# Four transformer layers on one core: the binary weights' signs and scales move between the steps of the first projection, and two feed-forward slabs are loaded there

**Profile.** One profiled execution on the slowest core, in us unless ns is written; L12 is line 12 of the kernel. 1 busy time (PEld: TensorE's weight loads), 2 busy tenths in 40 slices (PEclk: granted clock), 3 DMA queues, 4 the chain that ended last, 5 costly groups with the idle time before them and its releaser, 6 DMA issues.

```text
span 1466.1 us, 20210 instructions
## 1 busy us (share of the span) xinstructions
PE 1113.0 (76%) x7526; PEld 456.1 (31%) x7526; DVE 871.3 (59%) x1773; ACT 577.3 (39%) x785; POOL 320.6 (22%) x514
## 2 busy tenths in 40 slices
PE   2769999895788639746555457878788988898887
PEld 1444444342233314312312111222222233333332
DVE  4212222003666679886888988657758577746663
ACT  2413333000554435126113246574445555434452
POOL 1114444004841102001011043700010032111220
PEclk9869999997899859677776768998879999999999
DMA  3421220003210001100200111411002110210100
GB/s 130 144 87 45 85 65 22 0 0 94 65 29 18 12 1 55 34 6 20 62 13 22 56 53 36 138 29 31 17 27 74 50 32 23 77 54 28 53 18 29
DMA packets 53590, 67.14 MB, mean 46 GB/s; under 512 B 9494, under 2 KB 43412, under 8 KB 53488
## 3 DMA queue, kind: packets, MB, share of 16 engines
q1 hardware_dynamic: 49516, 55.95, 12.5%
q0 software_dynamic: 3984, 9.98, 2.4%
HBM read 46.82 MB, written 18.82 MB: 45 GB/s over the span
## 4 chain that ended last, share of the span: by engine, by line
PE 36%; DVE 31%; ACT 5%; issue 4%; SPq 1%; DMA 1%; ACTq 0%; DVEq 0%
DVE w_mx L1388 13%; PE w_banks L653 10%; PE w_po L1303 9%; PE w_banks L1285 4%; PE w_banks L1257 4%; DVE w_region L1875 3%; PE w_banks L1245 2%; ACT w_pr L1331 2%; DVE w_region L1872 2%; DVE w_region L1853 2%; DVE w_region L1870 2%; PE w_banks L1313 2%; PE w_banks L1539 1%; DVE w_region L1868 1%; DVE w_region L1866 1%
## 5 line engine op out<-in xcount | busy, mean ns | idle before, releaser
L1388 DVE TENSOR_REDUCE w_mx<-w_banks 128x2 f32<-128x1024 f32 (+3 forms) x352 | 377.1, 1087 | 195.6 <-PE w_banks L1257 194.0
L1331 ACT ACTIVATE w_pr<-w_banks 128x1024 f32<-128x1024 f32 (+1 forms) x312 | 315.1, 1013 | 429.3 <-PE w_banks L1285 427.9
L1370 POOL TENSOR_SCALAR_AFFINE_SELECT w_pr<-w_pr 128x512 f32<-128x512 f32 (+1 forms) x184 | 104.7, 569 | 561.5 <-ACT w_pr L1331 561.3
L1285 PE MATMUL w_banks<-w_qs,w_ks 49*128 49x512 f16 (+7 forms) x832 | 137.1, 354 | 91.1 <-DVE w_mx L1388 60.0
L1257 PE MATMUL w_banks<-w_ks,w_qs 48*128 48x512 f16 (+7 forms) x832 | 144.8, 361 | 40.9 <-DVE w_mx L1388 23.1
L1303 PE MATMUL w_po<-w_pr,w_vz 128*17 128x512 f32 (+7 forms) x1152 | 155.1, 565 | 12.7 <-ACT w_ou L1353 12.7
L78 PE MATMUL f_pp<-xt,sl_region 128*128 128x512 f16 x672 | 149.1, 382 | 3.5 <-POOL sl_region L492 3.5
L1245 PE MATMUL w_banks<-mask_half,ident_half 64*128 64x128 bf16 (+1 forms) x768 | 67.0, 254 | 37.2 <-DVE w_mx L1388 16.8
L78 PEld LDWEIGHTS f_pp<-xt,sl_region 128*128 128x128 f16 x672 | 65.1, 98 | 84.8 <-issue 5.6
L466 DVE TENSOR_TENSOR sl_region<-sl_region,f_pp 128x512 f32<-128x512 f32 x28 | 19.3, 688 | 121.3 <-ACT sl_region L481 121.3
L1285 PEld LDWEIGHTS w_banks<-w_qs,w_ks 49*128 49x128 f16 (+1 forms) x832 | 41.8, 99 | 138.9 <-issue 57.5
(11 more groups left out here) (223 smaller groups left out, 1533.6 us busy)
## 6 DMA issues: line engine op xcount, KB each, us to landing
stack_scratch<-sl_region SPq DMA_DIRECT2D x102, 128.0 KB
w_qs<-stack_scratch SPq DMA_DIRECT2D x96, 96.0 KB, 2.3
sl_region<-in_L_gu SPq DMA_DIRECT2D x14, 512.0 KB
w_stage<-in_L_w POOLq DMA_DIRECT2D x36, 128.0 KB, 2.4
sl_region<-in_L_down SPq DMA_DIRECT2D x14, 256.0 KB
stack_scratch<-p_qk SPq DMA_DIRECT2D x24, 128.0 KB
w_ks<-stack_scratch SPq DMA_DIRECT2D x32, 96.0 KB, 2.6
bw_stage<-in_L_w SPq DMA_DIRECT2D x4, 640.0 KB, 6.0
```

The lines of the kernel that those rows point to most:

```text
L1285: mm = pe.matmul(g.banks.pair_at(f)[:, half, at:at + T - q0], g.ks[base:base + self.rows + 1, k_slot, k_place, j * P:(j + 1) * P], g.qs[ba ...
L1331: act.activation(g.probs.at(self.pr_fill[s])[:, :, 0:width], g.banks.pair_at(self.s_fill[s])[:, :, 0:width], ACT.Exp, scale=self.a.scale). ...
L1370: pool.affine_select(out=diagonal, in_=diagonal, compare_op=ALU.is_ge, fill=0.0, base=0, pattern=pattern, channel_multiplier=-1).then_inc( ...
L1388: dve.tensor_reduce(out, g.banks.pair_at(self.m_fill[m])[:, :, 0:heads * keys].rearrange("q h (p k) -> q h p k", k=keys), AX.X, ALU.max).t ...
```

**Old kernel.**

| what | before |
|---|---|
| median of 3 runs | 1462.56 us (1456.24 to 1465.91) |
| the profiled execution's own time | 1467.78 us |
| its span in the profile | 1466.1 us |
| mean granted TensorE clock over the span | 0.868 of full speed |
| busy over the span | PE 76%, DVE 59%, ACT 39%, POOL 22% |
| 60.50 to 65.00 us | PE 3.35 us busy, ACT 3.92, clock 1.00 |
| 65.00 to 71.40 us | PE 0.00 us busy, ACT 6.40, clock 0.50 |
| 71.40 to 87.30 us | PE 15.81 us busy, ACT 0.01, clock 0.56 |
| 87.30 to 94.00 us | PE 0.00 us busy, DVE 1.79, clock 0.88 |
| 94.00 to 102.20 us | PE 2.91 us busy, DVE 3.51, ACT 3.15, POOL 3.23, clock 0.50 |

**Task.**

```python
def bitnet_linear(x, weight, scale_param):                 # layer 2: q, k, v and o
    s = jnp.maximum(jnp.mean(jnp.abs(weight), axis=1), 1e-08)
    binary_w = jnp.sign(weight / s[:, None])
    y = jnp.einsum('bsi,oi->bso', x, binary_w)
    return y * (s * scale_param)[None, None, :]            # nan_to_num left out

def _L0_ffn_ref(x, ...):                                   # layer 0: 512 -> 1792 -> 512, rank 4
    def _anemll_linear(x, w, su, sv):
        w_eff = w * (su @ sv)
        return jnp.einsum('bsh,oh->bso', x, w_eff)
    a = _anemll_linear(x, gate_w, gate_su, gate_sv)
    b = _anemll_linear(x, up_w, up_su, up_sv)
    d = jax.nn.silu(a) * b
    return _anemll_linear(d, down_w, down_su, down_sv)

x = L0_attn_x                                              # 2 x 512 x 512
xn = _layernorm(x)
s = _L0_attn_ref(xn, ...)                                  # 32 heads, 1 kv head, head size 16
g = _silu(_L0_ffn_ref(xn, ...))
x = x + s * g
...
s = _L2_attn_ref(xn, ...)                                  # bitnet_linear for q, k, v, o
```

**Change tried.** The raw weights of layer 2 are brought in during the first normalization, twice: transposed as before (for the signs), and in their natural layout, one output row per partition, as ten tiles of 128 x 512 (a second input array, `L2_natural`). ACT takes a pair of signs behind each of the first four projection steps, and behind each of the ten steps the absolute values of one natural tile, whose sum over the row it accumulates in the same instruction (`accum_out`). PE's sums of absolute values are gone; in their place DVE multiplies the identity by the mean of each of five row tiles, and five fp32 matmuls of 128 x 128 with ones spread those means over all partitions. The first two feed-forward slabs are loaded by SP at the start of the projection; the low-rank slice `svd` is still loaded at the start of the feed-forward phase.

```diff
--- before.py
+++ after.py
@@ -117,7 +117,7 @@
             pool.wait_ge(masked, 5)
 
 
-def norm_and_split(nc, tag, g, weights, x_in=None, small=()):
+def norm_and_split(nc, tag, g, weights, x_in=None, small=(), binary=None):
 
 
     with Phase(nc, tag, "x_here stats aggr var std rstd normed turned hi lo w_hi w_lo small_here "
@@ -137,6 +137,8 @@
                 sp.dma_start(stage, dram).then_inc(here, 16)
             for dst, src in small:
                 sp.dma_start(dst, src).then_inc(small_here, 16)
+            if binary is not None:
+                binary.load(sp)
             if small:
                 sp.wait_ge(small_here, 16 * len(small))
 
@@ -200,26 +202,30 @@
 class BinaryWeights:
 
 
-    def __init__(self, nc, stack, g, a, sign_qkv, sign_o, w_view, cols_src, rows_src):
-        self.nc, self.g, self.w_view, self.cols_src, self.rows_src = nc, g, w_view, cols_src, rows_src
+
+    def __init__(self, nc, stack, g, a, sign_qkv, sign_o, w_view, natural, cols_src, rows_src):
+        self.nc, self.g, self.w_view, self.natural = nc, g, w_view, natural
+        self.cols_src, self.rows_src = cols_src, rows_src
         self.n_qk, self.n_v, self.n_o = a.n_qk, a.n_v, D
+        self.n_col, self.n_row = a.n_qk // P, (a.n_v + D) // P
         self.sign_qkv, self.sign_o = sign_qkv, sign_o
-        self.cols = stack.enter_context(nc.sbuf_tensor("bw_cols", [P, a.n_qk // P], F32))
+        self.cols = stack.enter_context(nc.sbuf_tensor("bw_cols", [P, self.n_col], F32))
         self.rows = stack.enter_context(nc.sbuf_tensor("bw_rows", [P, a.n_v + D], F32))
 
     def __enter__(self):
-
-        nc, nch = self.nc, self.n_qk // P
+        nc, n = self.nc, self.n_col + self.n_row
         self.stack = stack = ExitStack()
-        names = ("w_here", "small_here", "signed", "absd", "col_sum", "row_sum", "part")
-        sems = [nc.alloc_semaphore(f"bw_{n}") for n in names]
+        names = ("w_here", "n_here", "small_here", "signed", "absd", "part", "spread", "row_sum")
+        sems = [nc.alloc_semaphore(f"bw_{name}") for name in names]
         Phase.held += sems
-        self.w_here, self.small_here, self.signed, self.absd, self.col_sum, self.row_sum, self.part = sems
-        self.pc = stack.enter_context(nc.psum_tensor("bw_pc", [P, BANK], F32))
-        self.pr = stack.enter_context(nc.psum_tensor("bw_pr", [P, 2, BANK], F32))
+        (self.w_here, self.n_here, self.small_here, self.signed, self.absd, self.part, self.spread, self.row_sum) = sems
         self.stage = stack.enter_context(nc.sbuf_tensor("bw_stage", [P, KC, self.n_qk + self.n_v + self.n_o], F32))
-        self.cs = stack.enter_context(nc.sbuf_tensor("bw_cs", [P, nch], F32))
+        self.by_row = stack.enter_context(nc.sbuf_tensor("bw_by_row", [P, n, D], F32))
+        self.mean = stack.enter_context(nc.sbuf_tensor("bw_mean", [P, n], F32))
+        self.diagonal = stack.enter_context(nc.sbuf_tensor("bw_diagonal", [P, self.n_row, P], F32))
+        self.cs = stack.enter_context(nc.sbuf_tensor("bw_cs", [P, self.n_col], F32))
         self.rs = stack.enter_context(nc.sbuf_tensor("bw_rs", [P, self.n_v + self.n_o], F32))
+        return self
 
     def __exit__(self, *exc):
         return self.stack.__exit__(*exc)
@@ -227,44 +233,44 @@
     def load(self, sp):
         for c in range(KC):
             sp.dma_start(self.stage[:, c, :], self.w_view[:, c, :]).then_inc(self.w_here, 16)
+        for k in range(0, self.n_col + self.n_row, 5):
+            sp.dma_start(self.by_row[:, k:k + 5, :], self.natural[:, k:k + 5, :]).then_inc(self.n_here, 16)
         sp.dma_start(self.cs[:, :], self.cols_src).then_inc(self.small_here, 16)
         sp.dma_start(self.rs[:, :], self.rows_src.partition_broadcast(P)).then_inc(self.small_here, 16)
 
-    def signs(self, act):
+    def sign(self, act, c):
+        n = self.n_qk + self.n_v
         act.wait_ge(self.w_here, 16 * KC)
-        for c in range(KC):
-            n = self.n_qk + self.n_v
-            act.activation(self.sign_qkv[:, c, :], self.stage[:, c, 0:n], ACT.Sign)
-            act.activation(self.sign_o[:, c, :], self.stage[:, c, n:], ACT.Sign).then_inc(self.signed, 1)
-        for c in range(KC):
-            act.wait_ge(self.signed, c + 1)
-            act.activation(self.stage[:, c, :], self.stage[:, c, :], ACT.Abs).then_inc(self.absd, 1)
+        act.activation(self.sign_qkv[:, c, :], self.stage[:, c, 0:n], ACT.Sign)
+        act.activation(self.sign_o[:, c, :], self.stage[:, c, n:], ACT.Sign).then_inc(self.signed, 1)
+
+    def magnitude(self, act, k):
+        act.wait_ge(self.n_here, 32)
+        act.activation(self.by_row[:, k, :], self.by_row[:, k, :], ACT.Abs,
+                       accum_out=self.mean[:, k:k + 1]).then_inc(self.absd, 1)
 
     def sums(self, pe):
-        stage, pc, pr, ones = self.stage, self.pc, self.pr, self.g.ones
-        pe.wait_ge(self.absd, KC)
-        for j in range(self.n_qk // P):
-            for c in range(KC):
-                mm = pe.matmul(pc[:, j:j + 1], stage[:, c, j * P:(j + 1) * P], ones[:, 0:1],
-                               start=c == 0, stop=c == KC - 1)
-        mm.then_inc(self.col_sum, 1)
-        for k, (at, n) in enumerate(((self.n_qk, self.n_v), (self.n_qk + self.n_v, self.n_o))):
-            for c in range(KC):
-                mm = pe.matmul(pr[:, k, 0:n], ones[:, :], stage[:, c, at:at + n], start=c == 0, stop=c == KC - 1)
+        pe.wait_ge(self.spread, self.n_row)
+        for k in range(self.n_row):
+            mm = pe.matmul(self.pr[:, k // 4, k % 4 * P:(k % 4 + 1) * P], self.g.ones[:, :], self.diagonal[:, k, :],
+                           start=True, stop=True)
         mm.then_inc(self.row_sum, 1)
 
     def scales(self, dve):
-        cols, rows, n_v, n_o = self.cols, self.rows, self.n_v, self.n_o
+        mean, n = self.mean, self.n_col + self.n_row
         dve.wait_ge(self.small_here, 32)
-        dve.wait_ge(self.col_sum, 1)
-        dve.tensor_scalar(cols[:, :], self.pc[:, 0:self.n_qk // P], 1.0 / D, 1e-8, ALU.mult, ALU.max).then_inc(self.part, 1)
+        dve.wait_ge(self.absd, n)
+        dve.tensor_scalar(mean[:, :], mean[:, :], 1.0 / D, 1e-8, ALU.mult, ALU.max).then_inc(self.part, 1)
+        dve.wait_ge(self.part, 1)
+        for k in range(self.n_row):
+            dve.tensor_scalar(self.diagonal[:, k, :], self.g.ident[:, :], mean[:, self.n_col + k:self.n_col + k + 1], None,
+                              ALU.mult).then_inc(self.spread, 1)
+        dve.tensor_tensor(self.cols[:, :], mean[:, 0:self.n_col], self.cs[:, :], ALU.mult).then_inc(self.part, 1)
         dve.wait_ge(self.row_sum, 1)
-        for k, (at, n) in enumerate(((0, n_v), (n_v, n_o))):
-            dve.tensor_scalar(rows[:, at:at + n], self.pr[:, k, 0:n], 1.0 / D, 1e-8, ALU.mult, ALU.max)\
+        for at, k in ((0, 0), (BANK, 1)):
+            to = min(at + BANK, self.n_v + self.n_o)
+            dve.tensor_tensor(self.rows[:, at:to], self.pr[:, k, 0:to - at], self.rs[:, at:to], ALU.mult)\
                 .then_inc(self.part, 1)
-        dve.wait_ge(self.part, 3)
-        dve.tensor_tensor(cols[:, :], cols[:, :], self.cs[:, :], ALU.mult).then_inc(self.part, 1)
-        dve.tensor_tensor(rows[:, :], rows[:, :], self.rs[:, :], ALU.mult).then_inc(self.part, 1)
 
 
 def store_parts(sp, g, a, b, j, rows, parts, stored):
@@ -275,7 +281,7 @@
                      parts(part)).then_inc(stored, 16)
 
 
-def project(nc, tag, g, a, w, vz, col, v_row, beside, binary):
+def project(nc, tag, g, ins, a, w, vz, col, v_row, beside, binary, slabs):
 
     nch = -(-a.n_qk // P)
     order = [j for j in range(nch) if j * P >= a.n_q] + [j for j in range(nch) if j * P < a.n_q]
@@ -287,6 +293,7 @@
             block, qk_made, hi, lo, stored, v_made, v_out, ones_set), \
             nc.psum_tensor(f"{tag}_pq", [P, 3, BANK], F32) as pq, \
             nc.psum_tensor(f"{tag}_pv", [P, 2, BANK], F32) as pv, \
+            nc.psum_tensor("bw_pr", [P, 2, BANK], F32) as binary.pr, \
             nc.sbuf_tensor(f"{tag}_qk", [P, len(steps), 2, T], F16) as qk:
 
         @block.tensor
@@ -311,7 +318,9 @@
                 else:
                     act.activation(qk[0:rows, n, 0, :], pq[0:rows, n % 3, :], ACT.Identity,
                                    bias=col[0:rows, j:j + 1]).then_inc(hi, 1)
-            binary.signs(act)
+                if n < KC:
+                    binary.sign(act, n)
+                binary.magnitude(act, n)
 
         @block.gpsimd
         def _(pool):
@@ -333,7 +342,8 @@
 
         @block.sync
         def _(sp):
-            binary.load(sp)
+            for u in range(2):
+                load_slab(sp, ins, slabs, u, u, g.slab_here[u])
             for n, (b, j, rows) in enumerate(steps):
                 sp.wait_ge(lo, n + 1)
                 store_parts(sp, g, a, b, j, rows, lambda part: qk[0:rows, n, part, :], stored)
@@ -380,6 +390,14 @@
     pool.wait_ge(stacked, 16 * 6)
 
 
+def load_slab(sp, ins, slabs, i, u, here):
+
+    gu = KC * 2 * P
```

(30 more changed lines are left out.)

**Effect.** Faster: a run takes 1.3% less time than it did.

The changed kernel took 1443.93 us (median of 4 runs, 1442.72 to 1447.38) against 1464.24 us for the kernel before in the same comparison (4 runs, 1456.24 to 1467.43): ratio 0.9873, 95% interval 0.9829 to 0.9918. The forecast was 1442 us, 1434 to 1450. One of the 11 runs of a later variant (ACT's work behind all steps again) was a slow one, 1529.18 us at a granted clock of 0.767 where its ten others had 0.864 to 0.877, and is left out of that variant's ratio.

A forecast was written before the change was run, and what follows sets the result against it. The prediction took the 24.2 us between v and the barrier as wholly on the path. Removing 19.4 us there and 1.4 us of wait after it, 20.8 in sum, took 1462.6 to 1441.8 us: forecast 1442, between 1434 and 1450.

The forecast's parts named there:

- The tail and its two causes: Between v and the barrier: 24.2 us, all on the path, shrink to a 4.8 us chain, removing 19.4 us.
- ACT between the steps: Projection steps: signs plus one tile take 0.2 us over the period for four steps, absorbed by three PSUM banks.
- The chain that is left: Behind v: small DVE operation, five identity products, five fp32 matmuls of 0.44 us, two products; 4.8 us with handovers.
- handovers: Between engines in the chain behind v: counted within its 4.8 us, with no separate size stated.
- The wait behind the barrier: PE's wait after the barrier for slab and slice: 4.9 us becomes about 3.5, another 1.4 us gained.
- the arrival of the low-rank slice alone: After the barrier, with the slabs already loaded: the slice alone should come in about 3.5 us.
- The front: Kernel start: 5.2 MB more queued could delay normalization 23 us, giving 1465 us; x was taken as nearly untouched.

The follow-up runs named there:

- the binary part alone: The changed kernel with its slab part undone, both slabs loaded after the barrier as in the kernel before: median 1445.56 us, ratio to before 0.9913.
- the four variants of it: Changed kernel with ACT's work behind all steps (1454.03 us), PE's old sums (1452.66), slabs loaded after the barrier (1445.56), or binary loads ahead of x (1464.69).
- the second comparison: Follow-up kernels compared on one chip with the kernel before, which had 25 runs there: median 1461.09 us, 1455.46 to 1467.05.

**Why the prediction was right, with one term too small.**

The main cause: the end of the first projection had a tail that nothing overlapped, and the change empties it. Between PE's last matmul of v and DVE's last scale of the binary weights lay 24.2 us before and 4.9 us after, 19.3 of the 22.8 us by which the first gate/up matmul moved (102.3 to 79.4 us in the traces). The rest of the kernel kept that lead to the end of the span (1466.1 to 1442.7 us).

**The tail and its two causes.** The prediction had 19.4 us from here: ACT's work leaves the path since it fits ACT's idle 1.9 us in each step, and PE's 56 fp32 instructions, 15.8 us, give way to five products that it put at 0.44 us each. Both halves are shown. With ACT's signs and absolute values put behind the ten steps again, and all else as changed, the tail was 12.9 us instead of 4.9, and DVE waited 7.9 us for ACT; the kernel took 1454.0 us. With ACT left between the steps and PE's old sums put back, the tail was 16.8 us, and the kernel took 1452.7 us. Undoing them one at a time costs 8.0 and 11.9 us, and with neither (the kernel before, with the slabs alone moved) the tail is 23.8 us, 18.9 above the changed kernel's: the two are nearly additive, as they stood one behind the other. The two single costs add up to 19.8, 0.9 more, from two differences that partly cancel: with ACT at the end, its ten new tiles take 6.1 us where the four chunks of before took 4.7; and the old sums took 15.1 us right behind v but 15.4 behind ACT's work.

**ACT between the steps.** The prediction said that a step with both pieces would run 0.2 us over the period and that three PSUM banks would absorb it. A full step ran 2.60 us against 2.59, since two ACTIVATEs behind one another overlap a little in the trace (the next starts about 0.1 us before the last ends). PE never waited for it: its 120 matmuls of q and k ran without a gap, from 31.95 to 59.75 us. By the Trainium skill, page "ScalarE: Activation LUTs", section "What ACT_TABLE_LOAD costs", back-to-back ACTIVATEs overlap by about 93 ns; this trace agrees, with 0.83 us of signs at 42.04 and the next at 42.77.

**The chain that is left.** Forecast 4.8 us, measured 4.89: a small DVE operation, five products of the identity in 1.07 us, ten fp32 instructions of PE in 2.50 us, and two products of DVE in 0.89. The closeness is partly luck. The prediction read PE's part as five matmuls of 0.44 us, 2.2 in all, from a row in which eight instructions of 438 ns each were busy 2.1 us together. Each fp32 matmul shows as two instructions, and they overlap: the right reading of that row was ten instructions of some 0.26 us. The rest came from handovers, for which the prediction had left some 0.6 us and which took less.

**The wait behind the barrier: the term that was too small.** The prediction expected 1.4 us from loading the slabs early (4.9 to 3.5 us), and the wait shrank by 2.3 (4.90 to 2.60). The step that was mis-sized is the arrival of the low-rank slice alone, put at some 3.5 us. In the kernel before, 3.73 us lay between its issue and PE's start (90.30 to 94.03), but there it stood behind the slab's two loads, and PE waited for all three. In the changed kernel SP issues the slice first, at 68.85 us, and PE starts at 71.18, 2.33 later. With the binary part alone, the slice was issued at 69.59 behind the slab's two loads, PE started 3.85 us later, and the wait was 5.0 us. Whether the slab's own bytes or the slice held up behind them ended that wait is open, since PE waits for them together. The slab part alone, put on the kernel before, gave the short wait of 2.3 us but no time that the runs could tell (1461.5 against 1461.1 us; ratio 1.0003, 0.9981 to 1.0026).

**The front.** The strongest way against the gain was that the binary weights' loads (5.2 MB, 5.6 with the scales) would hold x back; the forecast took x, issued first, as untouched. DVE's wait for x was 8.62 us after and 8.95 before. That this hangs on the order of issue was shown by turning it round: with those loads issued ahead of x, x landed at 27.0 us instead of 12.6, and the kernel took 1464.7 us in its one run, no better than the kernel before. Its first gate/up matmul came 15.5 us later than in the changed kernel and 7.4 earlier than before; that nothing of those 7.4 us was left in the time is within the spread of the last stage (below). The prediction's 1465 us for a front that holds x back came from a delay of 23 us, and the one measured was 14.4, so that the two times agree is luck. By the Trainium skill, page "DMA: Bandwidth & Descriptors", section "Queues, rings and completion order", each DMA engine takes the descriptors of a queue's ring in order. The two runs agree, with x at 12.6 and 27.0 us, though 7.7 of the 14.4 us passed before x was issued at all.

**What the sum did not have.** 1.2 us of the head's gain lie ahead of the end of v, where the change only adds work beside PE's. They go with the moment at which the granted clock rose to 1.00, just behind the start of the projection: at 34.9 us in the changed kernel and at 37.7 before. The stretch from 35 to 38 us, in the kernel before, after, and in the variant with ACT's work at the end (columns: us, busy us of PE, PEld, DVE, ACT, POOL with instructions, granted clock, DMA share, GB/s):

```profile
35.00:38.00 3.00, 3.00 (x8) 0.78 (x7) 0.14 (x1) 0.68 (x1) 0.00 (x0) 0.55 1.02 418
```

```profile
35.00:38.00 3.00, 3.00 (x15) 1.17 (x13) 0.74 (x1) 1.83 (x3) 0.94 (x2) 1.00 0.95 367
```

```profile
35.00:38.00 3.00, 3.00 (x9) 0.78 (x7) 0.05 (x1) 0.68 (x1) 0.13 (x1) 0.57 0.88 326
```

The variant has the same loads and the same instructions on all engines as the changed kernel up to its rise, and yet 0.57, like the kernel before. So the change does not bring the early rise by itself. Whether it makes it more frequent is not shown. Counted from the projection's first matmul, the rise came 2.9 us later in the changed kernel and 2.6, 3.4, 5.6 and 5.7 in the four variants of it; it came 5.9 us later in the kernel before and 4.4 in that kernel with the slabs alone moved. I give the change only the other 21.6 us (19.3 + 2.3). By the Trainium skill, page "TensorE: Matmul & The Clock Gate", section "What's actually happening", the clock's monitor runs freely and is not reset when a kernel starts, so the moment of the rise varies from run to run, by 0.5 us either way. These traces agree that it varies, but not by how much, and the measurement decides: the rise came 2.9 us after the projection's first matmul in one and 5.9 us after it in another.

**The size against the medians.** The medians gave 20.3 us (1464.24 to 1443.93) in the first comparison, and 17.2 us if 1443.93 is set against the 1461.09 us of the 25 runs of the kernel before in the second comparison; the changed kernel was not run there. The woven stage behind the head, from the last down matmul to the end, took 1119.8 to 1132.6 us in the traces of the two kernels and five variants, with no change to it. That spread of 13 us is more than the slab part and more than either half of the binary part, which is why those were read from the head of the trace. It also makes the nearness of 1442 to 1443.9 us partly luck. What makes that stage vary was not tried.

**What to carry to other kernels.**

Work that belongs to a later layer and stands at the end of a phase with a barrier behind it is wholly on the path: look for an engine that idles in each step of the loop ahead (here ACT, 1.9 of 2.6 us) and put the work there in pieces that together fill no more than that gap, with its loads issued a phase earlier but behind the load that the phase itself waits for. A reduction over partitions by fp32 matmuls with ones (15.8 us here) can be left to the engine that makes the values, at 0.19 us a tile beside the 0.62 of the tile itself, if a second copy of the data in the other layout can be loaded in idle time; then only the small result has to be spread. Read a transfer's own time from a place where it stands first in its queue and is waited for alone.

**What the runs showed of the hardware that was not expected.**

- PE can be busy without a pause and stay at the lower clock. In the run with the old sums directly behind v, the granted clock was 0.50 from 64.5 to 77.0 us with PE busy 12.5 of 12.5 us on fp32 matmuls, first of 1 and 128 columns and for the last 2 us of 512; it was 0.99 from 77.0 to 79.6 us, still in the 512-column ones. The kernel before shows the same, 0.50 from 71.4 to 84.0 us with PE busy 12.54 of 12.60. In the changed kernel the clock had already fallen during the last small matmuls of v (0.67 from 61.4 to 63.7 us, PE busy 2.29 of 2.30, after 0.84 of the 1.90 us ahead of them).
- The accumulated sum of an absolute-value ACTIVATE appears as an instruction of its own, 0.19 us beside 0.62 us for 128 x 512.
- An issue on SP's queue took long where much had been issued ahead of it: that of the 2.5 KB of scales took 7.63 us in the changed kernel, from 13.62 to 21.25 us, behind 5.2 MB of weights, where in the kernel before, behind 2.6 MB, it took 0.72 us. Nothing waited for it there. With the binary loads first, the issue just ahead of x took 3.71 us, and x was issued only behind it.
